# A megakernel's set-up taken apart and spread over the first batch, SBUF buffers counted anew, and a new table of issue order

## The chip, the core and the metric

One NeuronCore of a Trainium2 chip runs one program for all 32 batches. The metric is the device time of one launch in microseconds (us), the median of three runs. Engines are named as in the profile: PE (matmul) and PEld (its weight load), DVE, ACT, POOL, and SP, which here issues every DMA.

## What is computed

The reference is one adaLN block over x of 32 batches x 256 tokens x 128 channels, in fp32. Cut to what matters:

```python
sa, ca, ga, sb, cb, gb = silu(c) @ wmod                      # per batch
h = layernorm(x) * (1 + ca) + sa
x = x + ga * attn(h)     # 16-head attention over all tokens, and a second one inside segments
                         # (segment = argmax(h @ protos.T)), both projected and fused
h = layernorm(x) * (1 + cb) + sb
x = x + gb * ffn(h)      # two layers: shift tokens, qkv, l2norm, rotary, attention in
                         # windows of 64 (8 heads of 64), out projection, layernorm, gated GELU, w2
```

## The kernel before

Each batch is cut into some 115 named steps (`ops`, L65): `stats`, `xrstd`, `norm`, `xnt` (transpose), `h`, `qk`, `qk_copy`, `qk_split` (q and k cut into three bf16 parts on POOL), `scatter` (parts to DRAM), `gather` (back into QA and KA, with the heads on rows; 12 DMAs for each half of the heads), `seg_rows` (one-hot segment rows into QA and KA), then `s` and `s_max` (16 head pairs: the row maxima), `mturn`, `mload` (maxima into QA), `st`, `st_exp`, `pv`, `oq`, `ont`, `proj`, `fus` and `fus_x1` (the attention's result); then two FFN layers with `qkv`, `rot_sin`, `rot_sum`, `turn`, eight heads of `ls`, `ls_max`, `ls_exp`, `ls_norm`, `lt`, `lt_copy`, `lo`, then `wo`, `shift`, `f_mean`, `f_sq`, `f_var`, `f_h`, `gg`, `ga`, `w2`; and `out`, `store`. A step is written here as name(batch, ...), so `s(1,0)` is the first score step of batch 1.

No loop over batches sets the order. `plan` (L213) sorts the steps of each engine by `batch * PERIOD_US + WHEN[name]`, a table of numbers in the file, and every engine then runs its own list in that order, each step waiting for the semaphores of the steps it needs. So each engine is in order: a step that waits holds up all behind it. The same walk hands out PSUM banks and the buffers of SBUF that `SLOT_COUNTS` (L332) counts; who gets a used buffer waits for the step that freed it (`FREED`). Batches overlap: while batch b is in its FFN, batch b + 1 is in its attention.

Ahead of the lists stands a set-up in each engine's block. SP issues 16 weight loads on one semaphore (L658) and two loads of ones (L663). DVE clears QA and KA, waits for all 16 loads, makes the rotary tables (L973), the modulation (L988 to L998) from a matmul of PE (L1254) and silu(c), folds weights and biases (L1002 to L1018) from matmuls of PE (L1257 to L1270); ACT and PE wait for all of it, and only then does the first `stats` (L1027) of batch 0 run. Three waits there decide:

```python
act.wait_ge(w_loaded, 16 * N_LOADS)
...
act.wait_ge(fold_step, 20)
...
pe.wait_ge(set_dve, N_SET)
```

Of the kernel before, what the change touches and what calls it, by code (L numbers as in the profile page):

```python
# [64 lines left out]
def ops(batches):  # L65
# [7 lines left out]
    def norm(b, tip, n):  # L73
# [6 lines left out]
        op("f_h", *v, on="dve", us=1.17 if n else 1.54, after=[("f_rstd", *v)] + ([] if n else [("fin", b - NF)]),  # L80
           closes=[("MEAN", *v), ("VAR", *v), ("NF", *v)])

    def layer(b, l):
# [3 lines left out]
        for j in range(6):  # L87
# [3 lines left out]
            if j < 4:  # L91
# [3 lines left out]
                op("rot_sin", *vj, on="pool", us=1.7, after=[("qkv_copy", *vj)], opens=[("rot2", "ROT2", *vj)], closes=[("QS", *vj)])  # L95
# [14 lines left out]
        for p in range(FH // 2):  # L110
            op("ls", *v, p, on="pe", us=0.66, lag=0.2, after=[("turn_copy", *v, j) for j in range(4)] + [("rnorm_step", *v)] + ([("ls", *v, p - 1)] if p else []),
               opens=[(kind, use, *v, 2 * p + z) for kind, use in (("bank", "LS"), ("sm", "SM")) for z in range(2)])
            for h in (2 * p, 2 * p + 1):
# [3 lines left out]
                op("ls_rec", *vh, on="dve", us=0.08, after=[("ls_exp", *vh)])  # L117
# [24 lines left out]
    for b in range(batches):  # L142
# [6 lines left out]
        op("h", b, on="act", us=0.46, after=[("xnt", b)])  # L149
# [25 lines left out]
        for k in range(2):  # L175
            op("mparts", b, k, on="dve", us=0.79, after=[("s_max", b, p) for p in range(PAIRS // 2 * k, PAIRS // 2 * k + PAIRS // 2)]
# [22 lines left out]
        op("proj_bias", b, on="dve", us=0.85, after=[("proj", b), ("sing_mask", b), ("fus", b - 1)], closes=[("PROJ", b)])  # L199
# [128 lines left out]
def pool_of(kind):  # L328
# [6 lines left out]
PERIOD_US = 87.3199  # L335
# [16 lines left out]
    "qk_copy": {(0,): 174.695, (1,): 169.324},
    "qk_split": {(0,): 191.673, (1,): 188.303},
    "scatter": {(0,): 208.72, (1,): 196.289},
    "sing": {(): 225.842},
    "sing_mask": {(): 235.446},
    "v": {(): 229.469},
    "v_copy": {(): 232.939},
    "gather": {(0,): 210.272, (1,): 221.818},
    "seg_rows": {(0,): 211.091, (1,): 240.168},  # L360
    "s": {(0,): 204.24, (1,): 212.261, (2,): 218.316, (3,): 218.819, (4,): 222.275, (5,): 223.582, (6,): 223.951,
        (7,): 224.141, (8,): 240.077, (9,): 245.103, (10,): 245.657, (11,): 248.158, (12,): 248.856, (13,): 251.503,
        (14,): 252.959, (15,): 262.508},
    "s_max": {(0,): 202.874, (1,): 218.693, (2,): 221.996, (3,): 222.846, (4,): 225.241, (5,): 225.852, (6,): 226.04,
        (7,): 226.538, (8,): 242.465, (9,): 245.014, (10,): 247.272, (11,): 250.61, (12,): 254.698, (13,): 258.68,
        (14,): 261.593, (15,): 261.815},
    "mparts": {(0,): 229.599, (1,): 262.355},
    "mturn": {(0,): 233.112, (1,): 265.769},
    "mturn_copy": {(0,): 241.792, (1,): 263.066},
    "mload": {(0,): 244.031, (1,): 267.21},  # L370
# [112 lines left out]
def build(nc, x, w_qk, w_v, protos, w_o, w_f, cols, consts, qk_scale, w_qkv, w_out, w_1, w_2, c_t, w_mod, out, scratch):  # L483
    B = x.shape[0]
    assert B == BATCHES
    with ExitStack() as ctx:
# [138 lines left out]
        def end(*n):  # L625
            return S_DONE[signal_of(*n)]
# [995 lines left out]
```

## Time and profile before

| what | value |
|---|---|
| time, median of 3 runs | 2960.54 us (2957.61 to 2960.78) |
| the profiled execution's own time | 2959.06 us |
| span of its instructions | 2957.3 us |
| PE, DVE, ACT, POOL busy | 85%, 72%, 75%, 38% of the span |
| TensorE clock granted, mean | 0.978 of full speed |

How to read it: the span falls into a set-up, a fill in which batch 0 is alone, a long stretch in which one batch's worth of steps repeats, and an end in which the last batch is alone. A busy share is a mean over these. In a timeline row the first number is the start in us from the span's begin, the second the time that the merged instructions took, and [..] tells how long the engine had idled before and what ended that.

### The profile page before, as it was taken

Reading aid. Unit: us, or ns where it says so; the run is one execution under the profiler, and the core shown is the slowest. Engines: PE = TensorE matmul, PEld = TensorE weight load, DVE = VectorE, ACT = ScalarE, POOL = GpSimd, SP = SyncE. Lnnn points to the kernel's source line nnn. Section 1 sums busy time; section 2 is a strip of 40 time slices with the busy share of each in tenths; the row PEclk is TensorE's granted clock in tenths of the full one; section 3 lists DMA queues with packets and bytes.
Section 4 is the critical chain, followed back from the end, with each engine's and each line's share of the span. In section 5 each row is a group of like instructions: output and inputs, shape, how many; then the busy total and the mean of one; then the engine's idle time right before and its main releaser. Section 6 shows DMA issues by size and latency. Waiting matters only on the chain.

```text
span 2957.3 us, 62370 instructions
## 1 busy us (share of the span) xinstructions
PE 2502.1 (85%) x19213; PEld 1489.6 (50%) x19213; DVE 2136.6 (72%) x6037; ACT 2214.6 (75%) x5506; POOL 1114.7 (38%) x2125
## 2 busy tenths in 40 slices
PE   2688888888888888888888888888888888888886
PEld 2355555555555555555555555545555555555543
DVE  2677778777778877778877777877777887777753
ACT  0478877778777778787777877777877777788763
POOL 1143434343334343343434343434333433434231
PEclk7799999999999999999999999999999999999996
DMA  3111000111100111100011100011110011110000
GB/s 107 38 37 39 26 29 27 39 37 39 32 27 28 34 37 39 39 26 28 28 39 37 39 29 28 24 39 37 39 36 27 24 33 37 39 37 24 15 3 4
DMA packets 97414, 98.27 MB, mean 33 GB/s; under 512 B 7428, under 2 KB 83652, under 8 KB 96964
## 3 DMA queue, kind: packets, MB, share of 16 engines
q1 hardware_dynamic: 97092, 94.29, 9.9%
q8 instruction: 164, 2.69, 0.4%
q14 instruction: 158, 1.29, 0.1%
HBM read 59.62 MB, written 29.36 MB: 30 GB/s over the span
## 4 chain that ended last, share of the span: by engine, by line
PE 40%; ACT 23%; DVE 19%; issue 13%; POOL 3%; DMA 1%; SPq 1%; ACTq 0%; DVEq 0%; POOLq 0%
PE banks L1424 7%; ACT PT L855 6%; DVE negm L1082 6%; PE banks L1369 4%; PE banks L1458 4%; PE banks L1474 3%; PE banks L1514 3%; PE banks L1432 3%; PE banks L1356 3%; PE banks L1336 2%; ACT qT L903 2%; DVE Sm L1205 2%; ACT qs L886 2%; PE banks L1486 2%; ACT gel L933 2%
## 5 line engine op out<-in xcount | busy, mean ns | idle before, releaser
L760 POOL TENSOR_SCALAR Pr<-Pr,rsum 128x128 f32<-128x128 f32 (+1 forms) x1024 | 396.2, 403 | 918.2 <-DVE rsum L1211 918.2
L1082 DVE TENSOR_REDUCE negm<-banks 128x4 f32<-128x1024 f32 x512 | 614.8, 1214 | 152.4 <-PE banks L1336 152.4
L855 ACT ACTIVATE PT<-banks 128x1024 f32<-128x1024 f32 x512 | 516.4, 1036 | 89.5 <-PE banks L1356 89.0
L792 POOL TENSOR_TENSOR rot<-qs,rope 128x256 f32<-128x256 f32 x512 | 357.6, 728 | 199.6 <-ACT qs L886 196.1
L1424 PE MATMUL banks<-fqkv,sh 128*128 128x512 f32 x768 | 389.4, 616 | 30.1 <-ACT PT L855 20.5
L911 ACT ACTIVATE Pr<-Sm,nmx 128x128 f32<-128x128 f32 x512 | 203.9, 398 | 186.6 <-DVE nmx L1205 140.2
L1458 PE MATMUL banks<-con,Pr 128*128 128x128 f32 x1536 | 278.6, 291 | 58.7 <-POOL Pr L760 57.6
L1369 PE MATMUL banks<-PT,vaug 128*32 128x256 f32 x4096 | 274.1, 384 | 48.2 <-ACT PT L855 26.0
L1336 PE MATMUL banks<-KA,QA 56*128 56x256 bf16 x2048 | 204.6, 279 | 85.3 <-DVE negm L1082 26.3
L779 POOL COPY sh<-yT 64x256 f32<-64x256 f32 x128 | 50.1, 391 | 600.7 <-DVE yT L1233 323.6
L885 ACT ACTIVATE qsq<-banks 128x512 f32<-128x512 f32 x256 | 156.8, 612 | 137.2 <-PE banks L1424 137.2
L1155 DVE TENSOR_REDUCE ss<-qsq 128x8 f32<-128x512 f32 x256 | 171.2, 679 | 113.5 <-ACT qs L886 113.5
L1458 PEld LDWEIGHTS banks<-con,Pr 128*128 128x128 f32 x1536 | 165.8, 142 | 165.0 <-POOL Pr L760 121.7
L1356 PE MATMUL banks<-QA,KA 58*128 58x256 bf16 x2048 | 189.4, 274 | 52.9 <-DVE gat L1225 22.4
L912 ACT ACTIVATE Pr<-Sm,nmx 128x192 f32<-128x192 f32 x512 | 226.4, 442 | 0.0
L919 ACT ACTIVATE PTs<-banks 128x320 f32<-128x320 f32 x512 | 205.3, 426 | 26.8 <-PE banks L1458 23.8
L1205 DVE CUSTOM_DVE_ANT_0 Sm<-banks,con,rnn 128x192 f32<-128x192 f32 x512 | 212.0, 414 | 0.0
L1203 DVE CUSTOM_DVE_ANT_0 Sm<-banks,con,rnn 128x128 f32<-128x128 f32 x512 | 177.3, 346 | 38.8 <-issue 24.3
L1424 PEld LDWEIGHTS banks<-fqkv,sh 128*128 128x128 f32 x768 | 128.6, 190 | 144.1 <-issue 116.7
L1497 PE MATMUL banks<-hF,fw 128*128 128x256 f32 (+1 forms) x768 | 185.1, 392 | 15.2 <-DVE hF L1146 13.9
L1369 PEld LDWEIGHTS banks<-PT,vaug 128*32 128x32 f32 x4096 | 112.4, 109 | 157.2 <-issue 50.0
L1356 PEld LDWEIGHTS banks<-QA,KA 58*128 58x128 bf16 x2048 | 64.8, 94 | 235.5 <-issue 98.2
(178 smaller groups left out, 5312.7 us busy)
## 6 DMA issues: line engine op xcount, KB each, us to landing
scratch<-parts SPq DMA_DIRECT2D x64, 384.0 KB, 2.7
QA<-scratch SPq DMA_DIRECT2D x128, 96.0 KB
KA<-scratch SPq DMA_DIRECT2D x128, 96.0 KB
QA<-scratch SPq DMA_DIRECT2D x128, 64.0 KB
KA<-scratch SPq DMA_DIRECT2D x128, 64.0 KB
xt<-x_dram SPq DMA_DIRECT2D x32, 128.0 KB, 2.1
QA<-scratch SPq DMA_DIRECT2D x128, 32.0 KB
KA<-scratch SPq DMA_DIRECT2D x128, 32.0 KB
```

Source lines behind the costliest of these rows:

```text
L760: ins = pool.tensor_scalar(v, v, rsum[:, s, t:t + 1], 1.0, ALU.mult, ALU.mult)
L792: ins = pool.tensor_tensor(r[:, :, hf * z:hf * z + hf], q[:, :, hf * (1 - z):hf * (1 - z) + hf], sn[:, :, hf * z:hf * z + hf].broadcast_to ...
L855: act.activation(PT[:, slot("P", b, p)], pair("ST", b, p), ACT.Exp).then_inc(end("st_exp", b, p), 1)
L912: act.activation(Pr[:, r, P + WIN:3 * P], Sm[:, s, P:2 * P + WIN], ACT.Exp, bias=nmx[:, s, 1:2], scale=-1.0, accum_out=sums[:, r, 1:2]).th ...
L919: act.activation(PTs[:, slot("PTS", b, l, h)], bank("LT", b, l, h)[:, 0:2 * P + WIN], ACT.Copy).then_inc(end("lt_copy", b, l, h), 1)
L1082: dve.tensor_reduce(negm[:, :, :, p], pair("S", b, p), AX.X, ALU.max, negate=True).then_inc(end("s_max", b, p), 1)
L1205: dve.tensor_tensor_reduce(Sm[:, s, P:2 * P + WIN], src[:, P:2 * P + WIN], cst("mask1"), rnn[:, l, 1, h:h + 1], HIGHEST, ALU.add, ALU.min, ...
L1336: ins = pe.matmul(to[:, m, t, :], QA[r, p, P * t:P * t + P], KA[r, p, :], start=True, stop=True)
L1356: ins = pe.matmul(to[:, m, t, :], KA[r, p, P * t:P * t + P], QA[r, p, :], start=True, stop=True)
L1369: ins = pe.matmul(half("PV", b, j // 2)[32 * c:32 * c + 32, :], vaug[:, 4 * t + j // 2, at:at + AUGC], PT[:, slot("P", b, 2 * j + c // 2), ...
L1424: pe.matmul(bank("QKV", b, l, j), sh1[:, l, P * t:P * t + P], fqkv[:, l, INNER * z:INNER * z + INNER], start=True, stop=True).then_inc(end ...
L1458: ins = pe.transpose(to[:, at:at + P], pr[:, P * k:P * k + P], ident)
```

## The change

It has three parts.

1. **The begin.** The loads get five semaphores, and stand in another order: c and w_mod first, x of batch 0 third, then what the first attention needs; the rotary tables and ones go ahead of the first `scatter`, the four FFN weights ahead of the first `mload`. The set-up becomes functions that `run` calls once, ahead of the first step of a name (`ahead`): on DVE `set_mods` ahead of the first `hot` (with the memsets of QA and KA at its end), `set_rope` ahead of the first `v_copy`, `fold_layers` ahead of the first `fus_x1`; on PE `fold_weights` ahead of the first `qk`, `hidden_bias` ahead of the first `fus`; on ACT a wait for `set_dve` ahead of the first `qk_copy`. The arithmetic is the same.
2. **SBUF.** Layer norm (`nf`) and local output (`of`) have one buffer instead of two; local scores (`sm`), their exponentials (`pr`) and transposes (`pt`) five instead of three. The main exponentials (`ptp`) keep three.
3. **The order.** All numbers of `WHEN` are new, with some durations in `ops`; so is `gather`, which now waits for each of its two `scatter` steps just ahead of the six DMAs that read it, where it waited for both at its begin.

```diff
-SLOT_COUNTS = {"bank": BANKS, "nf": 2, "hf": 2, "qsq": 2, "qs": 3, "rot2": 3, "rot1": 4, "sm": 3, "pr": 3, "pt": 3, "of": 2,
+SLOT_COUNTS = {"bank": BANKS, "nf": 1, "hf": 2, "qsq": 2, "qs": 3, "rot2": 3, "rot1": 4, "sm": 5, "pr": 5, "pt": 5, "of": 1,
-    "scatter": {(0,): 208.72, (1,): 196.289},
+    "scatter": {(0,): 197.353, (1,): 205.52},
-    "seg_rows": {(0,): 211.091, (1,): 240.168},
+    "seg_rows": {(0,): 197.658, (1,): 251.984},
...
-        def run(engine, steps):
+        def run(engine, steps, ahead=()):
+            ahead = dict(ahead)
             for _, n in PLAN:
+                if n[0] in ahead:
+                    ahead.pop(n[0])()
                 if n[0] in steps:
                     steps[n[0]](*n[1:])
...
+            for dst, src in ((ct, c_t), (wmod, w_mod)):
+                sp.dma_start(dst, src).then_inc(mod_loaded, 16)
+            def first_loads():
+                for dst, src in ((con[:, 0:c], consts[:, 0:c]), (con[:, c:c + NT * NSEG], consts[:, e:CONST_W])):
+                    sp.dma_start(dst, src).then_inc(con_loaded, 16)
+                for dst, src in ((col[:], cols), (wo[:], w_o), (wf[:], w_f), (wqk[:], w_qk), (pro[:], protos), (wv[:], w_v)):
+                    sp.dma_start(dst, src).then_inc(first_loaded, 16)
...
             def gather(b, k):
-                for m in range(2):
-                    sp.wait_ge(*done("scatter", b, m))
                 if b >= 1:
                     sp.wait_ge(*done("st", b - 1, PAIRS // 2 * k + PAIRS // 2 - 1))
                 slots = slice(PAIRS // 2 * k, PAIRS // 2 * k + PAIRS // 2)
                 for m in range(2):
+                    sp.wait_ge(*done("scatter", b, m))
...
+                {"scatter": later_loads, "mload": layer_loads})
...
+            ahead = {"xb": lambda: act.wait_ge(fold_step, 6), "qk_copy": lambda: act.wait_ge(set_dve, N_SET),
...
+            def set_mods():
+                dve.wait_ge(mod_full, 1)
...
+                dve.wait_ge(con_loaded, 16 * N_CON)
+                dve.wait_ge(first_loaded, 16 * N_FIRST)
+                dve.wait_ge(fold_full, 1)
...
+                dve.memset(QA[:], 0.0).then_inc(set_dve, 1)
+                dve.memset(KA[:], 0.0).then_inc(set_dve, 1)
+                dve.wait_ge(set_pool, 9)
...
+            def fold_layers():
+                dve.wait_ge(*done("fus", 0))
+                dve.wait_ge(late_full, 1)
...
+                {"hot": set_mods, "v_copy": set_rope, "fus_x1": fold_layers, "rot_cos": lambda: dve.wait_ge(rope_set, 8),
...
+            def hidden_bias():
+                pe.wait_ge(layers_loaded, 16 * N_LAYERS)
...
+                            ins = pe.matmul(fo[0:m, k:k + 1], fw1[:, l, at:at + m], cv(f"lb{l}"), start=True, stop=True)
+                ins.then_inc(late_full, 1)
```

How the instructions move, at three places. First DVE at the program's begin, before: the memsets of QA and KA, then the tables (`rope`), then silu.

```order
L961 MEMSET QA 128x2048
L962 MEMSET KA 128x2048
L963 MEMSET onesb 2x256
L964 MEMSET ones 8x128
L966 CAST identb<-con 128x128
L968 TENSOR_SCALAR bias<-col 128x1 x2
L969 TENSOR_TENSOR center<-con 128x128
L973 SCALAR_TENSOR_TENSOR rope<-qT 128x128 x8
L978 TENSOR_SCALAR qT<-qT 128x32
```

The same now, from the fold of the fusion weights (`wlf`) to the first instruction of `hot` (L1079):

```order
L1012 COPY wlf<-banks 128x128
L1013 TENSOR_TENSOR fold<-banks,col 128x1
L1015 TENSOR_SCALAR gfb<-mods,fold 128x32
L1016 CAST identb<-con 128x128
L1018 TENSOR_SCALAR bias<-col 128x1 x2
L1019 TENSOR_TENSOR center<-con 128x128
L1020 MEMSET onesb 2x256
L1021 MEMSET ones 8x128
L1022 MEMSET QA 128x2048
L1023 MEMSET KA 128x2048
L1079 TENSOR_REDUCE lmax<-banks 128x2
```

The memsets went from ahead of everything to the end of the folds, just ahead of `hot`, and the tables to a later place.

Second SP, the DMAs of batch 1, before: after `mload(0,1)` (QA from mT) both `scatter` steps, then `gather(1,0)`, of which the first three are shown.

```order
L708 DMA QA<-mT 2x8x256 x2
L675 DMA scratch<-parts 128x6x256 x2
L690 DMA QA<-scratch 24x1x2048
L692 DMA KA<-scratch 24x1x2048
L690 DMA QA<-scratch 16x1x2048
```

And now:

```order
L724 DMA QA<-mT 2x8x256 x2
L692 DMA scratch<-parts 128x6x256
L717 DMA QA<-ohq 8x8x256
L717 DMA KA<-ohk 8x8x256
L692 DMA scratch<-parts 128x6x256
L706 DMA QA<-scratch 24x1x2048
```

The two DMAs of `seg_rows(1,0)` (from ohq and ohk) came from behind `gather(1,0)` to between the two `scatter` steps, and stand so in every batch.

Third PE ahead of the first `fus` (L1403 and L1404 before, L1442 and L1443 now), before:

```order
L1390 MATMUL banks<-con,on 128x128 x4
L1336 MATMUL banks<-KA,QA 128x256 x4
L1397 MATMUL banks<-onT,wo 128x256
L1403 MATMUL banks<-onT,wlf 128x256
L1404 MATMUL banks<-onT,wf 128x256
```

And now:

```order
L1375 MATMUL banks<-KA,QA 128x256 x4
L1429 MATMUL banks<-con,on 128x128 x4
L1436 MATMUL banks<-onT,wo 128x256
L1313 MATMUL banks<-col,fw 128x1 x4
L1313 MATMUL banks<-col,fw 85x1 x2
L1313 MATMUL banks<-col,fw 128x1 x4
L1313 MATMUL banks<-col,fw 85x1 x2
L1442 MATMUL banks<-onT,wlf 128x256
L1443 MATMUL banks<-onT,wf 128x256
```

The twelve matmuls of `hidden_bias` stand between `proj` and `fus`; before, they were in the set-up (L1265).

## Rows read from the trace of the kernel before

**Rows 1.** The page: the chain's shares by engine; s_max (busy, mean ns, idle before).

```profile
PE 40%; ACT 23%; DVE 19%; issue 13%; POOL 3%; DMA 1%; SPq 1%; ACTq 0%; DVEq 0%; POOLq 0%
...
L1082 DVE TENSOR_REDUCE negm<-banks 128x4 f32<-128x1024 f32 x512 | 614.8, 1214 | 152.4 <-PE banks L1336 152.4
```

**Rows 2.** Line L1403 (fus): durations min/median/max in ns, first and last start.

```profile
L1403 PEld LDWEIGHTS banks<-onT,wlf x64: 190/192/333, 119.6 to 2834.0; 128*128 128x128 f32 x64
L1403 PE MATMUL banks<-onT,wlf x64: 379/382/796, 119.6 to 2834.2; 128*128 128x256 f32 x64
```

**Rows 3.** Timeline of the set-up and the first steps, 0 to 50 us.

```profile
3.42 1.76 DVE L962 MEMSET KA<- 128x2048 uint32 x1 [0.38 <-issue]
...
19.05 0.23 ACT L810 ACTIVATE qT<-qT 128x32 f32<-128x32 f32 x1 [17.05 <-DMA qT<-w_mod_dram]
...
19.52 1.70 DVE L973 SCALAR_TENSOR_TENSOR rope<-qT 128x128 f32<-128x128 f32 x8
...
22.07 2.74 PE L1254 MATMUL banks<-qT 128*128 128x32 f32 x12 [22.07 <-DVE qT L982]
...
25.58 4.70 PE L1265 MATMUL banks<-col,fw 128*128 128x1 f32 x24
...
40.44 0.61 POOL L746 CAST parts<-qk 128x512 bf16<-128x512 f32 x1 [5.55 <-ACT qk L849]
...
44.22 4.24 SPq L675 DMA_DIRECT2D scratch<-parts  x2
```

**Rows 4.** DMA issues up to 60 us: KB each, median us from issue to landing.

```profile
qT<-qk_scale_dram SPq DMA_DIRECT2D x1, 256.0 KB, 5.3
...
wv<-w_v_dram SPq DMA_DIRECT2D x1, 128.0 KB, 2.7
```

**Rows 5.** Timeline of the fill, 50 to 125 us.

```profile
50.85 0.75 SPq L690 DMA_DIRECT2D QA<-scratch  x1
...
65.69 2.54 PE L1336 MATMUL banks<-KA,QA 56*128 56x256 bf16 x20 [22.90 <-DMA KA<-ohk]
...
96.47 0.74 SPq L690 DMA_DIRECT2D QA<-scratch  x1
...
97.44 0.26 DVE L1074 TENSOR_SCALAR singB<-ones,cnt 8x128 bf16<-8x128 f32 x1
...
111.95 0.61 PE L1336 MATMUL banks<-KA,QA 56*128 56x256 bf16 x4 [4.58 <-DMA KA<-scratch]
...
119.63 1.22 PE L1403 MATMUL banks<-onT,wlf 128*128 128x256 f32 x2 [1.06 <-DVE onT L1128]
```

**Rows 6.** Windows: busy time and count by engine, then granted PE clock, DMA share, GB/s.

```profile
108.00:120.00 12.00, 5.75 (x23) 3.45 (x24) 4.77 (x11) 0.00 (x0) 0.00 (x0) 0.54 0.22 74
```

**Rows 7.** Waits, 1000 to 1876 us (ten batches): us in total, times, longest.

```profile
ACT Pr L911 <- PE banks L1458: 13.4, 19, 1.0
...
DVE Sm L1203 <- issue: 7.2, 21, 0.8
```

**Rows 8.** Timeline of PE around 1472 us.

```profile
1471.86 0.39 PE L1336 MATMUL banks<-KA,QA 56*128 56x256 bf16 x4
1472.18 0.55 PE L1458 MATMUL banks<-con,Pr 128*128 128x128 f32 x3
1472.56 1.03 PE L1292 MATMUL banks<-hA,wqk 128*128 128x256 f32 x4
```

**Rows 9.** Timeline, one engine each, 1478 to 1509 us.

```profile
1478.62 0.48 ACT L849 ACTIVATE qk<-banks,col 128x256 f32<-128x256 f32 x1
...
1482.99 0.42 DVE L1217 TENSOR_TENSOR yT<-yT,banks 128x256 f32<-128x256 f32 x1 [0.22 <-PE banks L1486]
...
1491.08 0.74 SPq L690 DMA_DIRECT2D QA<-scratch  x1
...
1491.29 0.27 DVE L1074 TENSOR_SCALAR singB<-ones,cnt 8x128 bf16<-8x128 f32 x1
...
1508.82 0.39 PE L1336 MATMUL banks<-KA,QA 56*128 56x256 bf16 x4
```

More of the change, by code:

```diff
@@ L175, in ops @@
         for k in range(2):
-            op("mparts", b, k, on="dve", us=0.79, after=[("s_max", b, p) for p in range(PAIRS // 2 * k, PAIRS // 2 * k + PAIRS // 2)]
+            op("mparts", b, k, on="dve", us=0.88, after=[("s_max", b, p) for p in range(PAIRS // 2 * k, PAIRS // 2 * k + PAIRS // 2)]
                + [("mturn", b - 1, k)])
@@ new lines @@
+    "stats": {(): 99.271},
+    "xrstd": {(): 117.072},
+    "norm": {(): 123.226},
+    "xnt": {(): 157.3},
+    "h": {(): 158.009},
+    "xb": {(): 162.405},
+    "logit": {(): 177.095},
+    "hot": {(): 181.701},
+    "oht": {(): 187.284},
+    "oht_copy": {(): 188.044},
+    "oht_rows": {(): 185.237},
+    "qk": {(0,): 173.635, (1,): 168.135},
+    "qk_copy": {(0,): 178.064, (1,): 170.087},
+    "qk_split": {(0,): 189.617, (1,): 195.344},
+    "scatter": {(0,): 197.353, (1,): 205.52},
+    "sing": {(): 237.252},
@@ new lines @@
+    "pv": {(0,): 267.229, (1,): 269.571, (2,): 270.698, (3,): 274.702, (4,): 277.408, (5,): 282.653, (6,): 289.539,
+        (7,): 298.658},
+    "pv_copy": {(0,): 272.118, (1,): 283.12, (2,): 289.147, (3,): 295.321},
+    "oq": {(0,): 300.164, (1,): 300.591},
+    "oq_norm": {(0,): 295.799, (1,): 293.842},
+    "ont": {(): 303.394},
+    "ont_copy": {(): 299.446},
+    "proj": {(): 304.211},
+    "proj_bias": {(): 303.215},
+    "fus": {(): 306.65},
+    "fus_x1": {(): 309.251},
+    "f_mean": {(0,): 309.466, (1,): 357.893, (2,): 406.383},
@@ L677, in gather @@
             def gather(b, k):
-                for m in range(2):
-                    sp.wait_ge(*done("scatter", b, m))
                 if b >= 1:
@@ L713, in store @@
                 sp.dma_start(out[b].rearrange("(t p) d -> p t d", p=P), osb[:]).then_inc(end("store", b), 16)
-            run(sp, {"x_load": x_load, "scatter": scatter, "gather": gather, "seg_rows": seg_rows, "mload": mload, "store": store})
+            run(sp, {"x_load": x_load, "scatter": scatter, "gather": gather, "seg_rows": seg_rows, "mload": mload, "store": store},
+                {"scatter": later_loads, "mload": layer_loads})
             sp.wait_ge(end("store", B - 1), 16 * B)
@@ new lines, in set_rope @@
+            def set_rope():
+                dve.wait_ge(rope_loaded, 16 * N_ROPE)
+                for l in range(LAYERS):
+                    for k in range(4):
+                        dve.scalar_tensor_tensor(out=rope[:, l, k], in0=rotary[:, P * k:P * k + P].rearrange("p (t d) -> p t d", t=NT),
+                                                 scalar=-1.0 if k < 2 else 1.0, in1=qsc[:, l, k, :].unsqueeze(1).broadcast_to([P, NT, FD]),
+                                                 op0=ALU.mult, op1=ALU.mult).then_inc(rope_set, 1)
@@ L1266, in _ @@
[L1266 to L1275 removed]
+            pe.wait_ge(con_loaded, 16 * N_CON)
```

375 lines of the change are left out of this document (174 added, 201 removed), and 18 rows, old and new, of the table WHEN.

## The prediction, made blind

> **What bounds the kernel now.** Read first the chain of waits [rows 1]: PE has 40% of it, ACT 23%, DVE 19%, and 13% is issue. No engine is the bound alone; the chain hops between three engines that are all in order, so a stall of any of them can count and a microsecond saved on one often doesn't. Then the line of `fus`, which runs once a batch [rows 2]: from 119.6 to 2834.2 us are 31 steps, 87.6 us a batch. The whole is a fill of 119.6, 31 x 87.6, and an end of 2957.3 - 2834.2 = 123.1. Last the timeline of the begin [rows 3], and the fill's behind it: the loads hold everything until 19.05, and batch 0's first POOL step (`qk_split`) starts at 40.44. The change works on the fill surely, and on the 87.6 by an order that the profile can only bound: 0.1 us a batch is 3.1 us in all.
>
> **The begin, step by step.** c and w_mod are now the first loads, 400 KB. Before, the first two loads (384 KB) had landed 1.18 + 2.7 = 3.9 us after the begin [rows 4], where `wv` was the second, issued at 1.18; I take 4.1. Silu is 0.23 on ACT [rows 3] and about 1 us more with its three small DVE steps, then PE's modulation 2.74 [rows 3], to about 8.1, and 1.8 for DVE's twelve small steps by their durations before: 10.0. The loads that the folds wait for end 1480 KB into the queue; before, 1465 KB had landed when `qk_scale` had, issued at 4.96 and 5.3 later [rows 4]: 10.3. From there run the folds, PE and DVE in turn, 3.2 us by their durations before, then identb, bias and center, 0.6, the two memsets of ones, 0.4, and those of QA and KA, 1.76 each with a gap between, 3.9 in all [rows 3]. `set_dve` is full at about 18.4. ACT's first `qk_copy` waits for just that; both copies take 1.7, and POOL's first split starts at 20.2 instead of 40.44. `h` and the first `qk` lie ahead of 18.4 and cost nothing; if the memsets weren't there, PE's folds and `qk` would be next, at some 16.5.
>
> From POOL on it is the old path: two splits to 27.9 (before 40.44 to 48.1, when the second of the two `scatter` steps is issued [rows 3]), the second scatter, then `gather(0,0)`. Its first half needs only the first scatter and goes out at 28.4 instead of 50.85 [rows 5], -22.4. Its data queue behind those of a scatter in flight; I take **-22.0** for `s(0,0)`, which stood at 65.69, 14.8 after the first gather DMA [rows 5].
>
> What is given back on the way:
> - The tables (`rope`, 1.70 [rows 3]) now stand ahead of `v_copy(0)`, between `mparts` and `mturn_copy`, while DVE runs `s_max` without a break: **+1.7**.
> - The FFN weights, 3.1 of the 4.7 MB that had landed by 19.05, are some 12.5 us of transfer, ahead of `mload(0,0)`. The eight `s_max` of the first half, 8 x 1.2 = 9.7 us [rows 1], and `rope` hide them: 0. Without that cover it would be at most 3.
> - `seg_rows(1,0)` stands between the two `scatter` steps of batch 1 and waits for `oht_rows(1)` (`singB`, ending at 97.70 [rows 5]); the second scatter and the gather behind it wait too. Two issues (1.5) and the scatter's (0.4) put the first gather DMA at 99.6 instead of 96.47, and `s(1,0)` at 111.95, for which PE already waits 4.58 [rows 5], stands ahead of `oq(0)` and `fus(0)` on PE. By the two lags seen, 14.8 and 15.5 [rows 5], it is +2.4 to +3.1; I take **+2.8**.
> - `hidden_bias` is 24 weight loads and passes, 4.70 in the set-up [rows 3]. Near `fus(0)` the granted clock is 0.54 [rows 6], which is the 1.2 GHz level most of the time, and a weight load takes up to 333 ns instead of 190 [rows 2]: 24 x 0.333 = 8.0. PE idles 1.06 there anyway [rows 5]. So 3.6 to 6.9; I take **+6.0**, near the slow end, as PE waits just ahead.
> - `fold_layers`, 0.9 + 1.05 on DVE by its durations before, stands between `fus` and `fus_x1`: **+1.9**.
>
> The sum of the begin is -22.0 + 1.7 + 2.8 + 6.0 + 1.9 = **-9.6**. Its ends: -16 with the last three hidden half and the clock up, -4 with the loads 3 us later and the FFN weights uncovered.
>
> **SBUF.** One buffer for layer norm costs nothing: in PE's new order a `qkv` or `gg`, which needs the `f_h` that frees the buffer, stands between any `f_mean` and the next, so the wait has ended before it begins. The same holds for `of`: `wo` stands ahead of the next `lo`. Five local buffers end two waits: ACT for a `lt` to free `Pr`, 13.4 us in ten batches, and DVE ahead of `Sm`, 7.2 [rows 7], so 0 to 2.1 us a batch. What is late next is the maximum of DVE and POOL's `ls_norm`, which are as far behind as before; I take 0.2.
>
> **The order.** On PE the matmuls use the array in four shapes: 64 rows (`s`, `st`, `ls`), 32 columns (`pv`), 64 columns (`lo`) and all of it. A change of shape shows: `lt` after `s` (56*128, then 128*128) starts 0.07 us before the modelled end of the one before, `qk` after `lt` (both 128*128) 0.17 before it [rows 8]: 0.10 us a change. Counted in PE's order, there were 2195 changes and are now 2311, 3.7 more a batch: 0 to 0.37 us a batch, since some fall where PE waits anyway. I take 0.15. The Trainium skill ("TensorEngine Tiling (Array Packing)", Key Properties) says that changing the tiling mode, not just the tile, drains TensorE; by that rule alone the order would cost 116 x 0.10 = 11.6 us, by the chain's share of PE under half of it.
>
> On POOL, `qk_split(b,0)` now stands ahead of `shift(b-2,0,1)`. It can start when `qk_copy` ends, at 1479.10, and takes 3.8 (half of the two above): 1482.9. The shift waits for `yT`, which ends at 1483.41 [rows 9]. It is hidden with 0.5 to spare.
>
> On SP the `seg_rows` step stands between the scatters in every batch. It can go at 1491.56 (`singB`), and the first gather DMA at 1493.5 instead of 1491.08; with 14.8 to 15.5 of lag the data are there at 1508.3 to 1509.0, and PE comes to `s` at 1508.82 [rows 9], some 0.5 later in the new order, which puts a `turn` ahead of it. Before, 17.7 us lay between, over 2 us to spare; now about none. I take +0.05 a batch.
>
> So the 87.6 stays, -0.2 + 0.15 + 0.05, with ends at -2.1 and, by bounds of the same size as the waits moved, about +0.9. At the end two steps of batch 30 (`lt`, `lo`) move behind `fus(31)`, about 1.2 us of PE, against what the buffers save there: 0, within 2 either way.
>
> **The sum** against the profiled execution: 2959.06 - 9.6 = 2949.5. The median of the runs, 2960.54, is 1.5 above that execution, so I say **2950**.
>
> **The rivals.** About 0.2% (6 us) is what a measurement of this kernel tells from no change: faster means below 2954.6, slower above 2966.5.
> - *The cycle gets shorter.* The waits for `Pr` and `Sm` were on the chain. For it: they fall in the stretch where ACT, DVE and PE follow each other head by head. Against it: ACT's share of the chain is 23%. A third of 2.1 us, 0.7 a batch, gives 2950 - 22 = 2928; half of that 2939. Chance 0.20.
> - *The array's changes count in full*: +0.37 - 0.05 a batch, 2950 + 10 = 2960, no difference. For it: PE's 40%. Against it: PE idles an eighth of each batch. Chance 0.15. It is the skill's rule, which the rows bear out in kind.
> - *The gather comes late in every batch.* Place: `s(b,0)`, behind the second scatter, behind `seg_rows`. Price: each us by which its data miss PE's coming is 31 us in all. The point from which it decides is 0.55 us, where the sum is 2967; at 0.8 it is 2975, slower. For it: the slack falls from over 2 us to about none, and a gather that starts while a scatter is in flight shares its queue. Against it: the first half of the gather has its data ready early, and PE comes 0.5 later. Chance 0.15.
> - *The begin doesn't shorten as said*: the loads share one queue, and what is taken off the begin comes back at `mload(0,0)` and `fus(0)`: 2959. Chance 0.05.
>
> **How the numbers follow.** The forecast keeps 0.45; its own range is 2942 to 2957, of which about nine tenths lie below 2954.6. Faster: 0.41 + 0.20 + 0.01 = 0.62. No difference: 0.04 + 0.14 + 0.04 = 0.22. Slower: the gather's case with the worst of the others, 0.16. The range must leave out no more than 0.2: it runs from 2930, which leaves out the full third of the shorter cycle, to 2968, which leaves out most of the late gather.
>
> **What would show it.** Right: `s(0,0)` near 43.7, the first gather DMA at 28.4, `fus(0)` near 119.6 - 22 + 1.7 + 2.8 + 6 = 108, and 87.4 to 87.8 us from one `fus` to the next; no wait of ACT for a `lt`. Wrong in the cycle: a wait of PE's `s` for KA or QA of 10 or more times in ten batches (the late gather), or `fus` steps below 87.2 (the buffers). Wrong in the begin: ACT's first `qk_copy` later than 20, or `mload(0,0)` landing more than 3 us after its issue.

## The result, and the profile after

The changed kernel takes 2886.12 us (median of 3 runs, 2885.92 to 2892.03), the kernel before 2960.54: ratio 0.9758, 95% interval 0.9736 to 0.9780. The prediction said 2950 and 2930 to 2968, so the time lies far below its range. The profiled execution has a span of 2884.3 us against 2957.3.

The page after, the chain's shares by engine and the group of `s_max` (line, operation, busy us, mean ns, idle before):

```profile
DVE 46%; PE 26%; issue 12%; ACT 10%; POOL 4%; DMA 1%; SPq 1%; DVEq 0%; ACTq 0%; POOLq 0%
...
L1107 DVE TENSOR_REDUCE negm<-banks 128x4 f32<-128x1024 f32 x512 | 613.6, 1212 | 156.4 <-PE banks L1375 156.4
```

The line of `fus` after, which answers to [rows 2]:

```profile
L1442 PE MATMUL banks<-onT,wlf x64: 379/483/774, 112.2 to 2772.4; 128*128 128x256 f32 x64
```

The fill went from 119.6 to 112.2 (-7.4), the 31 steps from 87.56 to 85.80 us each (-54.5), and the end behind the last `fus` from 123.2 to 112.2 (-11.1). These add up to the span's 73.0. The chain, which was PE 40% and ACT 23% [rows 1], now runs through DVE for 46%. The prediction had `fus(0)` at 108, 4 us too early. What it missed most is the cycle, three quarters of the gain; the end's 11.1 goes for the most part with the granted clock of the two executions, as shown further down.

The begin after, from the timeline of the first 60 us (start, duration, engine, line, operation, idle before), which answers to [rows 3, 5]:

```profile
18.25 0.47 ACT L861 ACTIVATE qk<-banks,bias 128x256 f32<-128x256 f32 x1 [4.66 <-DVE KA L1023]
...
19.89 0.61 POOL L762 CAST parts<-qk 128x512 bf16<-128x512 f32 x1 [11.87 <-ACT qk L862]
...
27.95 0.76 SPq L706 DMA_DIRECT2D QA<-scratch  x1
...
42.48 2.54 PE L1375 MATMUL banks<-KA,QA 56*128 56x256 bf16 x20 [22.90 <-DMA KA<-scratch]
...
43.98 0.46 SPq L678 DMA_DIRECT2D fqkv<-w_qkv_dram  x1
...
53.36 1.70 DVE L1030 SCALAR_TENSOR_TENSOR rope<-qT 128x128 f32<-128x128 f32 x8
...
56.20 1.33 SPq L724 DMA_DIRECT2D QA<-mT  x2
58.22 0.61 PE L1375 MATMUL banks<-KA,QA 56*128 56x256 bf16 x4 [4.11 <-DMA KA<-scratch]
```

Down to `s(0,0)` each place lies within 1.3 us of the one foretold: 18.25 for 18.4, 19.89 for 20.2, 27.95 for 28.4, 42.48 for 43.7. Then PE waits 4.11 for the second half of the gather, which runs beside the weights issued from 43.98 on. The same timeline, 60 to 120 us:

```profile
66.03 0.61 PE L1395 MATMUL banks<-QA,KA 58*128 58x256 bf16 x4 [5.18 <-issue]
...
85.47 0.75 SPq L706 DMA_DIRECT2D QA<-scratch  x1
...
100.60 0.61 PE L1375 MATMUL banks<-KA,QA 56*128 56x256 bf16 x4 [7.56 <-DMA KA<-scratch]
...
107.78 4.56 PE L1313 MATMUL banks<-col,fw 128*128 128x1 f32 x24
...
112.20 1.20 PE L1442 MATMUL banks<-onT,wlf 128*128 128x256 f32 x2
```

`st(0,0)` waits 5.18 more; the row names no releaser, and e9 below points to the `mload` issued at 56.20. `hidden_bias` took 4.56 ahead of `fus(0)`, about as long as the 4.70 that it had taken in the set-up [rows 3].

The steady state: ten batches, `fus(10)` to `fus(20)`, of before (window, its length, then busy time and count of PE, PEld, DVE, ACT, POOL, granted PE clock, DMA share, GB/s):

```profile
995.25:1871.62 876.37, 766.26 (x5992) 455.83 (x5991) 662.74 (x1873) 690.65 (x1721) 346.73 (x661) 1.00 0.11 33
```

and of after:

```profile
971.97:1829.95 857.98, 769.78 (x5991) 453.34 (x5990) 670.15 (x1870) 691.78 (x1721) 351.25 (x660) 1.00 0.11 34
```

No engine got less to do: PE is busy 3.5 us more, DVE 7.4, ACT 1.1. The 18.4 us are idle time. Where it went shows in the waits of the same windows (us in total, times, longest), before:

```profile
ACT Pr L911 <- PE banks L1458: 13.4, 19, 1.0
...
ACT oT L861 <- PE banks L1369: 11.6, 10, 1.2
...
ACT sqF L868 <- PE banks L1410: 8.5, 10, 1.1
```

After, none of the three is left. ACT no longer waits for a `lt` to free `Pr`, nor for `pv(b,7)` ahead of `pv_copy(b,3)`, nor for `f_mean` ahead of `f_sq`.

### The profile page after: what moved, and what is told of

Read it like the earlier page. It is cut to its first block, busy times and chain, and to the rows that moved or that the text cites. A ratio compares the mean times of both kernels' runs of the same rounds, so it can differ in the third digit from the quotient of the medians.

```text
span 2884.3 us, 62374 instructions
## 1 busy us (share of the span) xinstructions
PE 2500.5 (87%) x19213; PEld 1476.3 (51%) x19213; DVE 2160.9 (75%) x6037; ACT 2217.8 (77%) x5506; POOL 1128.3 (39%) x2125
## 4 chain that ended last, share of the span: by engine, by line
DVE 46%; PE 26%; issue 12%; ACT 10%; POOL 4%; DMA 1%; SPq 1%; DVEq 0%; ACTq 0%; POOLq 0%
DVE negm L1107 15%; ACT PT L868 5%; DVE Sm L1230 4%; DVE Sm L1228 3%; PE banks L1408 3%; DVE ss L1180 3%; PE banks L1497 3%; PE banks L1463 2%; PE banks L1525 2%; DVE banks L1202 2%; PE banks L1395 2%; DVE rot L1202 2%; DVE rot L1213 2%; PE banks L1471 2%; PE banks L1553 2%
## 5 line engine op out<-in xcount | busy, mean ns | idle before, releaser
L1497 PE MATMUL banks<-con,Pr 128*128 128x128 f32 x1536 | 272.8, 287 | 44.7 <-POOL Pr L776 37.9
L1395 PEld LDWEIGHTS banks<-QA,KA 58*128 58x128 bf16 x2048 | 67.7, 94 | 255.4 <-issue 119.0
L1164 DVE TENSOR_TENSOR xcF<-banks,rsF 128x256 f32<-128x256 f32 x96 | 40.4, 421 | 195.9 <-ACT sqF L890 195.9
L1408 PEld LDWEIGHTS banks<-PT,vaug 128*32 128x32 f32 x4096 | 112.0, 109 | 146.7 <-issue 57.4
L916 ACT ACTIVATE qT<-banks 128x512 f32<-128x512 f32 x256 | 148.2, 595 | 49.5 <-PE banks L1471 45.5
```

Source lines behind the costliest of these rows:

```text
L1395: ins = pe.matmul(to[:, m, t, :], KA[r, p, P * t:P * t + P], QA[r, p, :], start=True, stop=True)
L1408: ins = pe.matmul(half("PV", b, j // 2)[32 * c:32 * c + 32, :], vaug[:, 4 * t + j // 2, at:at + AUGC], PT[:, slot("P", b, 2 * j + c // 2), ...
L1497: ins = pe.transpose(to[:, at:at + P], pr[:, P * k:P * k + P], ident)
```

## The experiments

Each is compared with the kernel before, run beside it on the same chip; as the chips differ between rows, rows are compared by their ratios. "Cycle" is the median of the 31 steps from one `fus` to the next in one profiled execution, "fill" the first `fus`, "end" what follows the last. The profiled execution can lie some us from the median of the runs (e11: 2960.24 against 2977.87).

| kernel | us | ratio (95%) | fill | cycle | end |
|---|---|---|---|---|---|
| before | 2960.54 | 1 | 119.6 | 87.54 | 123.2 |
| the change | 2886.12 | 0.9758 (0.9736 to 0.9780) | 112.2 | 85.77 | 112.2 |
| e1_begin_only | 2953.09 | 0.9976 (0.9964 to 0.9987) | 112.4 | 87.55 | 123.2 |
| e2_plan_only | 2922.73 | 0.9867 (0.9853 to 0.9882) | 127.2 | 86.39 | 114.5 |
| e4_slots_old_order | 2941.98 | 0.9932 (0.9918 to 0.9947) | 110.3 | 87.26 | 122.4 |
| e5_order_few_slots | 2918.81 | 0.9856 (0.9839 to 0.9872) | 111.7 | 86.62 | 115.7 |
| e6_order_layer0 | 2923.60 | 0.9875 (0.9860 to 0.9890) | 112.2 | 86.74 | 114.5 |
| e7_order_layer1 | 2876.75 | 0.9720 (0.9700 to 0.9739) | 114.1 | 85.15 | 117.7 |
| e8_gather_both | 2912.59 | 0.9841 (0.9826 to 0.9855) | 116.4 | 86.26 | 114.9 |
| e9_late_weights | 2881.16 | 0.9736 (0.9721 to 0.9752) | 105.6 | 85.78 | 117.5 |
| e10_sp_order | 2976.07 | 1.0047 (1.0031 to 1.0064) | 112.8 | 88.06 | 117.9 |
| e11_turns | 2977.87 | 1.0051 (1.0031 to 1.0071) | 117.2 | 87.67 | 113.4 |
| e12_turns_fus | 2932.02 | 0.9907 (0.9891 to 0.9924) | 113.6 | 86.91 | 116.3 |
| e13_all_but_layer0 | 2928.97 | 0.9902 (0.9883 to 0.9921) | 115.5 | 86.95 | 117.2 |
| e14_first_half | 2954.76 | 0.9988 (0.9978 to 0.9997) | 110.8 | 87.66 | 119.0 |
| e15_second_half | 2872.04 | 0.9706 (0.9690 to 0.9722) | 109.2 | 85.15 | 117.7 |
| e16_turns_alone | 2967.96 | 1.0032 (1.0020 to 1.0043) | 112.0 | 88.66 | 116.9 |
| e17_turns_fus | 2930.90 | 0.9904 (0.9890 to 0.9920) | 111.0 | 86.87 | 122.5 |
| e18_banks | 2907.31 | 0.9829 (0.9813 to 0.9846) | 111.3 | 86.27 | 114.5 |
| e19_fill | 2867.38 | 0.9687 (0.9673 to 0.9702) | 108.7 | 85.17 | 114.7 |

### Begin, buffers, order, gather

**e1** keeps the change's begin and takes the order (`WHEN`) and the buffers of before; **e4** has the order of before with the new buffers; **e2** is the reverse of e1 (the kernel before with the new `WHEN` and buffers).

```diff
-SLOT_COUNTS = {"bank": BANKS, "nf": 1, ... "sm": 5, "pr": 5, "pt": 5, "of": 1,
+SLOT_COUNTS = {"bank": BANKS, "nf": 2, ... "sm": 3, "pr": 3, "pt": 3, "of": 2,
```

> The changed begin (and the gather that waits for each scatter apart) with the order and the buffers of before. All theories but one: the fill ends at 112 as in the change, the cycle stays 87.5 us a batch and the end 123, so about 2952. Only if the begin sets the phase in which the engines meet, and so the cycle, would it be near 2886.

> The begin of before with the new order and the new buffers. If order and buffers make the whole gain of the cycle and of the end: 85.8 us a batch, an end of 112, and a fill about 7 longer than the change's, 2891 to 2896. If the begin has a part in the cycle: above 2900.

> The change with the order of before and the new buffers (five local ones, one for layer norm, one for local output). Theory 1, the waits for a free Pr and Sm buffer were on the path and five buffers end them under any order: the cycle is 85.8, the time 2886 to 2892. Theory 2, the order makes the gain and the buffers only permit it: the cycle stays within 0.3 us of 87.5, the time 2940 to 2953. In between: each has a part.

**e5** is the change with fewer local buffers:

```diff
-"sm": 5, "pr": 5, "pt": 5
+"sm": 3, "pr": 3, "pt": 4
```

> The change with its order and 3 Sm, 3 Pr and 4 PTs buffers instead of 5 each (with 3 PTs the new order cannot run). Theory 2, the order alone: 85.8 us a batch, 2886 to 2895. Theory 1 or both needed: the new order, which issues scores further ahead, now waits for buffers in each half of a batch, and the time is 2940 or more.

The begin alone is worth its 7.2 us of fill and nothing in the cycle (87.55). The buffers alone give 0.29 us a batch, the order with few buffers 0.93, both 1.78. So each gains more with the other: the buffers 0.29 in the old order and 0.85 in the new one (e5 to the change), the order 0.93 with few buffers and 1.49 with five. Both e4 and e5 lie between the two theories. e2 is the second case of its expectation, above 2900: with the begin of before the cycle is 86.39, not 85.8, and the fill 127. **e8** says why:

```diff
             def gather(b, k):
+                for m in range(2):
+                    sp.wait_ge(*done("scatter", b, m))
                 if b >= 1:
...
                 for m in range(2):
-                    sp.wait_ge(*done("scatter", b, m))
                     t = 0
```

> The change, but gather waits for both scatters of a batch ahead of its first DMA, as it did before. The run with the begin of before, which has this old gather too, had 86.2 to 86.4 us a batch instead of 85.7. If the old gather is the cause: 0.4 to 0.7 us a batch, 2898 to 2910. If it's something else of that begin: 2886.

It costs 0.49 us a batch and 4.2 in the fill, slightly above its expectation as a whole. The waits of PE in ten batches of e8 show the price's place, `s(b,0)`:

```profile
PE banks L1376 <- DMA KA<-scratch: 4.6, 10, 0.7
```

The change's kernel has no such row, and e2, which has the old gather, has the same one (4.6 us, 9 times). So the wait for each scatter apart, which costs nothing either way in the old order (e1), is what keeps the new order's gather in time.

### The weights in the fill

**e9** issues the layers' weights behind `mload(0,0)`:

```diff
                         .then_inc(end("mload", b, k), 16)
+                if (b, k) == (0, 0):
+                    layer_loads()
...
-                {"scatter": later_loads, "mload": layer_loads})
+                {"scatter": later_loads})
```

> The change, with the four loads of the layers' weights issued behind mload(0,0) instead of ahead of it. In the trace of the change s(0,8) waits 4.1 us for the gather's second half and st(0,0) 5.2 more for mload(0,0), which lands 9.8 us after its issue. If the weights in the same queue do that, the fill gets 5 to 9 us shorter and the time is 2877 to 2881. If the second half of the gather is late by itself: within 2 us of 2886.

The fill fell by 6.6, of which this profile's longer end takes 5.3 back (more on that below). The intervals of e9 and the change overlap, so it is the fill that is shown to be shorter, not the whole. Timeline of PE in e9, the steps that stood at 58.22 and 66.03:

```profile
54.18 0.61 PE L1377 MATMUL banks<-KA,QA 56*128 56x256 bf16 x4
...
59.05 0.61 PE L1397 MATMUL banks<-QA,KA 58*128 58x256 bf16 x4 [1.98 <-DMA QA<-mT]
```

The weights on one side and the gather's second half and `mload` on the other slow each other in the shared queue. DMA issues of the first 70 us after (KB, median us to landing):

```profile
fqkv<-w_qkv_dram SPq DMA_DIRECT2D x1, 1536.0 KB, 9.1
...
fw<-w_dram SPq DMA_DIRECT2D x1, 384.0 KB, 19.5
```

and in e9:

```profile
fqkv<-w_qkv_dram SPq DMA_DIRECT2D x1, 1536.0 KB, 6.4
...
fw<-w_dram SPq DMA_DIRECT2D x1, 384.0 KB, 10.0
```

### Which part of the order

The order is cyclic, so a kernel can take the new order in one stretch of the batch and the old one elsewhere, wherever on each engine both have done the same set of steps at the cut. Only `WHEN` differs between the kernels of this section; all have the change's begin and buffers. The first stretch runs from `gg` of the second layer over the first layer's local scores to `pv(b,0)`, the middle one to the second layer's `qkv`, and the second half from there over `fus` back to `gg`. The second half has three pieces, of which these rows show the core (local steps with layer and number):

```diff
 ACT, turns
-out_copy  pv_copy(3)  turn_copy(1,1)  turn_copy(1,0)  turn_copy(1,2)  qkv_copy(1,5)
+turn_copy(1,0)  turn_copy(1,1)  qkv_copy(1,5)  pv_copy(3)  turn_copy(1,2)
 PE, around fus
-lo(1,0)  lt(1,2)  fus  lt(1,3)  ls(1,3)
+fus  lt(1,2)  lo(1,0)  ls(1,3)  lt(1,3)
 PE, behind
-sing  qkv(0,0)  qkv(0,1)  wo(1)  v  qkv(0,2)  qkv(0,3)  f_mean(2)  mturn(0)
+qkv(0,0)  qkv(0,1)  wo(1)  v  qkv(0,2)  f_mean(2)  qkv(0,3)  f_var(2)  mturn(0)
```

> The change's begin, buffers and SP order, and on the other four engines the order of before, but the new order in the section around the first layer's local scores (on PE from gg of the second layer to pv(b,0); on DVE, ACT and POOL the steps that belong to it). Measured so far: the old order with the new buffers 87.26 us a batch and 2942 us, the new order 85.72 and 2886. Theory A, the gain is the scores of the first layer issued one step further ahead of the transposes that wait for POOL's ls_norm: most of the 1.5 us comes here, 86.0 or less and under 2905. Theory B, each section holds its own part: the trace of the change is 0.7 earlier at wo of the first layer, so 86.6 to 86.9 and 2915 to 2930. Theory C, the gain lies in the second layer: 87.2 and 2940.

> The other half: the new order only in the section around the second layer (on PE from turn(b,1,0) over fus and the first f_mean to gg of the second layer), the old one elsewhere, with the change's begin, buffers and SP order. Theory A: 87.0 or more, over 2930. Theory B: about 1.0 less than 87.26, so 86.2 to 86.5, and, as the end gets shorter too, 2900 to 2915. Theory C: 85.8 and under 2895.

The first stretch alone (e6, 86.74) gains 0.52 against e4, as theory B said. The second half alone (e7, 85.15) gains more than any theory gave it and beats the whole new order (85.77). Then a ladder, one piece more at a time:

> First rung of a ladder that takes the new order in, section by section (all rungs with the change's begin and buffers): only SP's order is new (seg_rows between the two scatters), the other engines have the order of before. The prediction priced this at +0.05 us a batch: against 87.26 with SP's old order 87.2 to 87.4, about 2942. If SP's order is what made the gain of 2.17 that the second layer's section showed: near 85.1, 2876.

> Second rung: also the new order from the first turn of the second layer to its scores ahead of fus (on ACT out_copy goes from ahead of the turn_copy steps to behind the exponentials, on PE both oq go ahead of the last turn and qkv, on POOL xrstd behind the rot_sin steps). Theory D, the turns and their copies, which PE waits for 13.4 us in ten batches, make most of the gain: 85.8 or less a batch, under 2900. Theory E, fus ahead of lt and lo makes it: 86.7 to 87.3, over 2925.

> Third rung: also the new order around fus (fus ahead of lt and lo of the second layer, its scores one step further ahead). Theory D: 85.1 to 85.6, as the rung before within 0.4. Theory E: 85.1 to 85.6 with a step of over 0.8 against the rung before. If the qkv steps and the turns of the next first layer (the section behind) have a part: 85.8 to 86.4.

> The change but for the section around the first layer's local scores, which has the order of before. With all but this section and the middle one (from pv(b,0) to the second layer's qkv, with POOL's qk_split and shift) the cycle was 85.09, with all of it new 85.72. If the first layer's section is what costs 0.63: 85.1, 2877. If the middle section does, where POOL now splits ahead of shift: 85.7, 2890 or more.

e10 came out at 2976, slower than any case; e11's cycle (87.67) and e12's (86.91) lie above all of theirs, and e13 at 86.95 is neither of its two. Three things stood in the way. The first: SP's new order scatters first what POOL's old order splits last; that turned out not to matter, as the rungs with SP's old order have the same cycle at the same clock (table below). The second: an order decides more than the order: the table that hands out PSUM banks follows from it. The waits of PE in ten batches of e10:

```profile
PE banks L1344 <- ACT qT L885: 13.3, 10, 1.3
```

In e10 `s(b,8)` takes the bank that `turn_copy(b-1,0,2)` frees; in e4, with the same order on all engines but SP, it takes that of `rot_cos(b-1,0,3)`, and has no such wait. e6, e10, e11, e12, e14, e16 and e17 all have it (11.0 to 13.3 us in ten batches), e4, e7, e13, e15 and the kernel before don't.

The third is the granted clock, which makes steps of the same kernel differ. Two steps of e16, in the columns of the windows above:

```profile
640.23:727.78 87.55, 76.80 (x602) 45.45 (x601) 66.44 (x190) 69.15 (x173) 35.14 (x67) 1.00 0.10 33
727.78:816.53 88.75, 78.30 (x602) 46.60 (x601) 66.53 (x190) 69.30 (x173) 35.12 (x67) 0.98 0.10 33
```

The longer step has one stretch of 3.4 us at 0.50, the 1.2 GHz level,

```profile
756.60:760.00 3.40, 3.40 (x17) 2.53 (x15) 2.35 (x8) 2.39 (x6) 0.00 (x0) 0.50 0.13 39
```

and shortly before it PE idled twice, for that bank and for one more copy:

```profile
754.29 0.39 PE L1344 MATMUL banks<-KA,QA 56*128 56x256 bf16 x4 [1.35 <-ACT qT L885]
...
756.32 0.56 PE L1455 MATMUL banks<-qT 64*128 64x128 f32 x4 [0.61 <-ACT qT L885]
```

So e16's cycle of 88.66 is a mix: between its first step and its last, 14 steps have a clock of 1.00 and a median of 87.58, and 15 have 0.98 and 88.79. The waits alone don't settle it, as the step of 87.55 has both and stays at 1.00. But leaving out the first two steps and the last, such stretches 28 to 30 us behind `fus` show only in e10, e11, e12, e16 and e17 (15 steps of e16, 8 of e10, 3 to 5 of the others). All of these have the wait for the bank; e6 and e14 have it too, and no such stretch there. So the halves with their own SP orders, and the pieces:

> The two halves of the new order apart, each with the SP order that belongs to it (in the ladder SP's new order met POOL's old one, so that the first scatter on SP waited for the later split). Here the new order from gg of the second layer through the first layer's local scores and the middle section to the second layer's qkv, with POOL's and SP's new order; the rest old. Theory F, the second layer's half makes nearly all of the 1.54 us: 87.0 to 87.4 a batch and 2930 to 2945. Theory G, both halves have a like part: 86.3 to 86.7, 2915 to 2925.

> The other half: the new order from the second layer's turns over fus to gg, with POOL's and SP's old order elsewhere. Theory F: 85.7 or less, and as the gather goes out earlier than in the run with this section and SP's new order, not above its 85.09, 2868 to 2878. Theory G: 86.3 to 86.7, 2905 to 2920.

> Of that half only the first piece, the turns and scores ahead of fus, with SP's old order. In the trace of before ACT's pv_copy(b,3) waits 1.16 us a batch for pv(b,7) with the turn_copy steps queued behind it, and PE then waits 1.34 for turn_copy; the new order has two turn_copy steps and a qkv_copy ahead of it. Theory D, that is the gain: 86.0 to 86.4 a batch, 2895 to 2915. Theory E, the piece around fus is: 87.0 to 87.3, 2935 to 2942.

> Of that half the first piece and the one around fus (fus ahead of lt(1,2) and lo(1,0)), with SP's old order. Theory D: within 0.3 of the run before. Theory E: 0.8 or more under it. If the last piece, qkv and turns of the next first layer, has a part: above the whole half's cycle by over 0.3.

Theory F held for the second half (e15): 2.1 us a batch against e4. e14, the first half, came out slower than either theory, at 87.66 with the wait for the bank in it. The half isn't without effect: its first stretch alone gains 0.52 (e6, with that wait too), and the middle stretch, which e14 adds, takes it back.

The pieces are best compared by those steps whose granted clock is 1.00 (medians, us):

| order on the other engines | SP's new order | SP's old order |
|---|---|---|
| as before | e10 87.89 | e4 87.26 (`s(b,8)` with another bank) |
| new up to the scores ahead of `fus` | e11 87.63 | e16 87.58 |
| also new around `fus` | e12 86.86 | e17 86.85, e18 86.25 (other banks) |
| also the last piece | e7 85.15 | e15 85.12 |

Theory D fell: in e16 ACT's 11.6 us of waiting for `pv(b,7)` are gone, and from e10 to e11, with `s(b,8)` waiting in both, the step is only 0.26 shorter. The piece around `fus` gives 0.73 to 0.77, just under the 0.8 of theory E. **e18** is e17 with one number changed that the planner hands banks out by, so that the order is the same, six uses of PSUM a batch get other banks, and `s(b,8)` is one of them:

```diff
-op("rot_cos", *vj, on="dve", us=0.61,
+op("rot_cos", *vj, on="dve", us=0.61 if l else 0.76,
```

> The run with the second half's first two pieces (86.77 us a batch), with the same order on every engine, and six of a batch's PSUM banks handed out otherwise (one number of the planner changed), so that s(b,8) no longer takes the bank that turn_copy(b-1,0,2) frees. In the runs where it does, PE's s waits 13.3 us in ten batches for turn_copy; where it doesn't, it doesn't. Theory H, the hand-out of banks costs that much: 86.77 - 0.6 to 1.3, so 85.5 to 86.2 a batch and 2892 to 2913. Theory I, the wait is covered and the last piece of the order (qkv and turns behind) makes the step to 85.07: 86.6 to 86.8, 2925 to 2932.

The six uses together are worth 0.60 us a batch (86.87 to 86.27; theory H asked for 86.2 or less), less than half of the wait of 1.33, which is gone in e18. That it is `s(b,8)` among the six is argued from this wait. With 0.60 taken off, e16's steps at full clock would be 0.28 under e4's, which agrees with the 0.26 above: that is theory D's part. Ten batches of e17, then of e18, then of e15, which adds the last piece:

```profile
982.00:1854.55 872.55, 771.12 (x5992) 454.29 (x5990) 663.83 (x1871) 692.23 (x1721) 350.93 (x660) 0.99 0.11 33
```

```profile
974.87:1839.27 864.40, 768.30 (x5992) 452.36 (x5991) 662.52 (x1870) 692.11 (x1721) 350.92 (x660) 1.00 0.11 34
```

```profile
964.30:1816.34 852.04, 760.90 (x5992) 451.42 (x5991) 656.80 (x1870) 691.96 (x1721) 350.93 (x660) 1.00 0.11 34
```

ACT is as busy in all three. From e18 to e15 ten batches shrink by 12.4 us. The waits of ACT in e18:

```profile
ACT sqF L850 <- PE banks L1418: 8.4, 10, 1.1
...
ACT vF L872 <- PE banks L1432: 6.4, 20, 0.5
```

In e15 the first is gone and the second is

```profile
ACT vF L872 <- PE banks L1432: 2.0, 10, 0.2
```

That is 12.8 us less waiting, the size of the step. As ACT's busy time is the same, its idle time had to fall by the step's size; what the rows tell is where, as ACT's other rows stay within 2 us. The cause is argued from them (the piece has other swaps too): with `f_mean(2)` a place earlier on PE, ACT's `f_sq` finds it done, and the `qkv_copy` steps queued behind it go on.

### A version that beats both

**e15** is that version, in 2872.04 us. **e19** adds three edits of the fill to it:

```diff
+                if (b, k) == (0, 0):
+                    layer_loads()
...
-                dve.memset(QA[:], 0.0).then_inc(set_dve, 1)
-                dve.memset(KA[:], 0.0).then_inc(set_dve, 1)
...
+            def set_ops():
+                pool.memset(QA[:], 0.0).then_inc(set_pool, 1)
+                pool.memset(KA[:], 0.0).then_inc(set_pool, 1)
...
             def s_max(b, p):
+                if (b, p) == (1, 0):
+                    fold_layers()
...
             def s_(b, p):
+                if (b, p) == (1, 0):
+                    hidden_bias()
```

> A version that should beat both: the change's begin and buffers, the new order in the second half alone with SP's and POOL's old one (2872 us by itself), and three edits of the fill: the layers' weights are loaded behind mload(0,0); the memsets of QA and KA go from DVE to POOL; hidden_bias and fold_layers go ahead of s(1,0) and its s_max, where PE waits 7.6 us and DVE 17 in the trace of the change. By their prices 5 to 7, 2 to 4 and 5 to 7 us less: 2855 to 2862. If the fill gives back part of it, as s(1,0) waits for SP's gather whatever PE does: 2862 to 2868.

It runs in 2867.38; the intervals of e15 and e19 overlap, so it isn't shown to be faster. The fill is only 0.5 shorter, since the memsets did harm (below): `s(0,0)` stands at 47.44 instead of the change's 42.48, and what the other two edits win from there to `fus(0)`, 61.3 us instead of 69.7, pays for it. Without the move of the memsets the fill would be some 5 us shorter, an estimate from 47.44 and 42.48; that wasn't tried.

## Why the prediction was wrong, point by point

**The begin.** The -22.0 at `s(0,0)` measured 42.48 - 65.69 = -23.2, and at `s(1,0)` (111.95 to 100.60) -11.35 were left. The tables' 1.7 stand ahead of `v_copy` as said. With the `seg_rows` step the first gather DMA of batch 1 stands 4.8 us behind POOL's last split, where it stood 2.8 behind it: 2.1 for the 2.8 foretold. `hidden_bias` and what surrounds it cost 3.9 from `s(1,0)` to `fus(0)` for the 6.0. The missed term is the layers' weights, taken as hidden with 3 at most: 6.6 by e9. The prediction looked for what hides their transfer on DVE, and they share the queue with the gather's second half and `mload`, for which PE waits. Its own sign for this came: `mload(0,0)` landed some 9.8 us after its issue, if the start of `st(0,0)` at 66.03 marks the landing, and not within 3.

**The buffers.** Taken as 0.2 us a batch, measured 0.29 in the old order and 0.85 in the new one. The rival "the cycle gets shorter" built on just these two waits; its direction was right, but by itself its mechanism gives a sixth of the gain of 1.78.

**The order: the step that failed.** The prediction priced what the new order adds and endangers, 0.15 for array changes and 0.05 for the gather, and gave it no gain of its own: "so the 87.6 stays". The runs show -0.93 with few buffers and, on top of the five, -1.49. The sign for a wrong cycle, steps below 87.2, came, but the prediction had put it down to the buffers. The waits that ended were in the trace before, 1.2 and 0.85 us a batch of ACT waiting for `pv(b,7)` and `f_mean`, with copies queued behind that PE needs next. The prediction never laid the new order of ACT and PE beside these waits. Moving one of them would not have done: of the wait for `pv(b,7)` some 0.3 was kept (e10 to e11), and the rest came only with the pieces behind, 0.7 to 0.8 around `fus` and 1.1 in the last one, which together make the second half's 2.1.

**The array's changes.** PE's busy time rose by 3.5 us in ten batches with 3.7 changes more in each, which would be the 0.10 a change of [rows 8]. Other runs don't bear this out as a price: e18 and e15 have the same number of changes, two more a batch than e4, and PE is busy 7.4 us less in e15 than in e18, and 5.4 less than in e4. So what a change costs isn't shown, and it did not decide. The rule of the Trainium skill ("TensorEngine Tiling (Array Packing)", Key Properties) is that a change of mode drains TensorE; by that rule alone the change would have been slower. The rows of [rows 8] agree in kind, and the measured time went the other way.

**SP and POOL.** The split on POOL is hidden as said: `shift` still waits for `yT`, now with 0.88 to spare behind the split (0.5 foretold).

```profile
1450.35 0.39 POOL L795 COPY sh<-yT 64x256 f32<-64x256 f32 x1 [0.88 <-DVE yT L1242]
```

`seg_rows` between the scatters costs nothing in the cycle (e7 and e15). The late gather, the rival on the slower side, did not come, thanks to the wait for each scatter apart: without it, e8, it comes and costs 0.49 a batch, just under the 0.55 from which it was to decide.

**The end.** Taken as 0 within 2, measured -11.1. The stretch from the last `fus` on, of before:

```profile
2834.02:2957.30 123.28, 85.18 (x383) 54.12 (x381) 47.63 (x163) 61.53 (x176) 31.20 (x68) 0.76 0.01 3
```

of after:

```profile
2772.12:2884.30 112.18, 74.53 (x392) 47.72 (x392) 48.31 (x168) 63.06 (x184) 32.13 (x70) 0.89 0.01 4
```

and of e9, the same order:

```profile
2767.30:2884.80 117.50, 80.09 (x392) 50.13 (x392) 48.50 (x168) 63.07 (x184) 32.16 (x70) 0.84 0.01 4
```

With the same order the end is 112 or 117, with PE's busy time 5.6 apart at a granted clock of 0.89 or 0.84. And e11, which has the order of before around `fus` and as many matmuls of PE in its end (383), has in an execution with the change's clock

```profile
2845.00:2958.40 113.40, 75.25 (x383) 47.41 (x381) 47.31 (x163) 61.86 (x177) 31.26 (x68) 0.89 0.01 4
```

Against before PE is busy 9.9 us less with as many matmuls, and the end is 9.9 shorter. So of the 11.1 us some 10 go with the clock, and about 1.2 are left, within the 2 foretold. Why the clock fell more in one execution than in another isn't shown, nor what the executions that were not profiled have there.

**What stays open.** Which swaps in the piece around `fus` make its part was not taken apart. The new first half costs 0.62 us a batch on top of the second (e15 to the change), with 8.9 us more PE busy time in ten batches, and with the middle stretch alone it is 1.80 (e13). A place to look is PE's `mturn`, which waits for DVE's `mhm` where the middle stretch is new. The change has this row,

```profile
PE banks L1383 <- DVE mhm L1121: 4.6, 10, 0.5
```

e13 has 10.0 there, and e15 and the kernel before have none. Whether it is the cause was not tried, nor what e14 would be with the other bank.

## What to carry to other kernels

When an in-order kernel is reordered, lay the new rows of every engine beside the waits of the trace: a wait with other work queued behind it can be a gain if the new order moves it, and the gain shows only when the waits that follow it on the path move too. Check also what an allocator makes of the order, as six uses of PSUM in other banks cost 0.6 us a batch here, and look at the granted clock of each step before two orders are compared. Large loads that share a queue with what the path waits for are not hidden by work elsewhere: here they cost 6.6 us.

## What the runs showed of the hardware

The memset of QA or KA takes 1.76 us on DVE and twice that on POOL, and while POOL ran the two, DVE's normalization of batch 0 stood still. Timeline of POOL in e19:

```profile
7.96 3.51 POOL L722 MEMSET QA<- 128x4096 bf16 x1
11.41 3.51 POOL L723 MEMSET KA<- 128x4096 bf16 x1
```

and of DVE:

```profile
8.05 7.02 DVE L1036 TENSOR_SCALAR xn<-xt,xmv,xrs 128x128 f32<-128x128 f32 x2 [1.25 <-POOL xrs L795]
```

The same two instructions take 0.60 in the change's kernel. The 7.02 is the sum of the two memsets. The Trainium skill ("SBUF — State Buffer", Who interferes with whom) says that DVE, in modes that `tensor_scalar` can enter, shares a port pair with GpSimd, which the first to come holds for its whole instruction; the row agrees in the full wait, and which mode DVE was in no run here shows.
